# Layer normalisation shared between VectorE and GpSimd at the start of an attention and expert kernel

## What was changed

GpSimd normalises the first three chunks as soon as VectorE has made their `std` (the reciprocal root); VectorE keeps all statistics, the Newton steps and the last chunk's eight tiles. `xn_ready` and `xn_stored` become one semaphore for each chunk. ScalarE copies turned tiles between its roots of the chunks instead of after the last one. The loads are put in another order, and the waits on them split: the identity alone before the first turn, four loads for queries and keys, eight more before the values. The column sums of the weights, and VectorE's part in them, come earlier. Stores of `xn` are awaited where their memory is written again. An unused float16 identity goes. Declarations of semaphores are left out.

```diff
...
@@ -280,7 +282,8 @@
         xv = x.rearrange("(t p) e -> p t e", p=P)
         CH = TILES // 4
         SUM_STORES = ((0, CH), (CH, 2 * CH), (2 * CH, 3 * CH), (3 * CH, TILES - 2), (TILES - 2, TILES))
-        W_LOADS = 14
+        W_LOADS = 8
+        QK_W_LOADS = 4
         W_BLOCK = 4 * DMA
         A_LOADS = 4 * DMA
         B_LOADS = (4 + SHIFTS) * DMA
@@ -291,28 +294,32 @@
 
         @block.sync
         def _(sp):
-            for c in range(4):
+            def load_x(c):
                 sp.dma_start(x_sb[:, c * CH:(c + 1) * CH, :], xv[:, c * CH:(c + 1) * CH, :]).then_inc(x_loaded[c], 16)
-            sp.dma_start(ident[:, :], c_ident).then_inc(w_loaded, 16)
-            sp.dma_start(identh[:, :], c_identh).then_inc(w_loaded, 16)
-            sp.dma_start(heads[:, :], c_heads).then_inc(w_loaded, 16)
+
+            load_x(0)
+            sp.dma_start(ident[:, :], c_ident).then_inc(ident_loaded, 16)
+            load_x(1)
+            sp.dma_start(wqk_sb[:, :, :], w_qk.rearrange("(k p) n -> p k n", p=P)).then_inc(qk_w_loaded, 16)
+            sp.dma_start(bqk_sb[:, :], b_qk).then_inc(qk_w_loaded, 16)
+            sp.dma_start(heads[:, :], c_heads).then_inc(qk_w_loaded, 16)
+            sp.dma_start(ones[:, :], c_ones).then_inc(qk_w_loaded, 16)
+            load_x(2)
+            load_x(3)
             sp.dma_start(wvr_sb[:, :, :], w_vr.rearrange("(k p) n -> p k n", p=P)).then_inc(w_loaded, 16)
             sp.dma_start(bvr_sb[:, :], b_vr.partition_broadcast(P)).then_inc(w_loaded, 16)
-            sp.dma_start(wqk_sb[:, :, :], w_qk.rearrange("(k p) n -> p k n", p=P)).then_inc(w_loaded, 16)
-            sp.dma_start(bqk_sb[:, :], b_qk).then_inc(w_loaded, 16)
             sp.dma_start(wout_sb[:, :, :], w_out.rearrange("(k p) n -> p k n", p=P)).then_inc(w_loaded, 16)
             sp.dma_start(bout_sb[:, :], b_out.partition_broadcast(P)).then_inc(w_loaded, 16)
             sp.dma_start(before[:, :], c_before).then_inc(w_loaded, 16)
-            sp.dma_start(ones[:, :], c_ones).then_inc(w_loaded, 16)
             sp.dma_start(route_c[:, :], c_route.partition_broadcast(P)).then_inc(w_loaded, 16)
             sp.dma_start(tokens[:, :], c_tokens).then_inc(w_loaded, 16)
             sp.dma_start(b1_all[:, :], b1).then_inc(w_loaded, 16)
             sp.dma_start(keys[SHIFT_AT:LOW_END, :, :], c_shift).then_inc(shift_loaded, 16)
 
             for c in range(4):
-                sp.wait_ge(xn_ready, (c + 1) * CH)
+                sp.wait_ge(xn_ready[c], CH)
                 sp.dma_start(xn_rows[0:S, :].rearrange("(t p) e -> p t e", p=P)[:, c * CH:(c + 1) * CH, :],
-                             xn[:, c * CH:(c + 1) * CH, :]).then_inc(xn_stored, 16)
+                             xn[:, c * CH:(c + 1) * CH, :]).then_inc(xn_stored[c], 16)
             sp.wait_ge(zeroed, 2)
             for rows in (xn_rows, sum_rows):
                 sp.dma_start(rows[S:S + 1, :], zero_row[:, :]).then_inc(zeros_stored, 16)
@@ -341,6 +348,8 @@
                     store_parts(nc_, mt)
                 for mt in range(2):
                     store_tiles(nc_, mt)
+            for c in range(4):
+                sp.wait_ge(xn_stored[c], 16)
             for n in range(4):
                 wait(sp, stored[n], S // 512 * STORES[n] * DMA)
             for n in range(2):
@@ -461,7 +470,7 @@
 
         @block.tensor
         def _(pe):
-            pe.wait_ge(w_loaded, W_LOADS * 16)
+            pe.wait_ge(ident_loaded, 16)
 
             def value_half(kt, k):
                 if k == 0:
@@ -474,22 +483,23 @@
 
 
             for n in range(TILES // 2):
-                pe.wait_ge(xn_ready, 2 * n + 2)
+                pe.wait_ge(xn_ready[2 * n // CH], 2 * n % CH + 2)
                 wait(pe, tr_copied, n - 3)
                 for k in range(KH):
                     for u in range(2):
                         last = nc.tensor.transpose(bank(n % 4)[:, (2 * k + u) * P:(2 * k + u + 1) * P],
                                                    xn[:, 2 * n + u, k * P:(k + 1) * P], ident[:, :])
                 last.then_inc(tr_ready, 1)
-                if n == TILES // 4:
+                if n == 4:
                     pe.wait_ge(abs_ready, 2)
                     for mt in range(4):
                         for k in range(KH):
                             last = nc.tensor.matmul(pv[:, mt:mt + 1], wqk_abs[:, k, mt * P:(mt + 1) * P], ones[:, 0:1],
                                                     start=(k == 0), stop=(k == KH - 1))
                     last.then_inc(cols_ready, 1)
-            pe.wait_ge(cols_added, 1)
-            nc.tensor.matmul(pv[:, 4:8], heads[:, :], col_sums[:, :], start=True, stop=True).then_inc(heads_ready, 1)
+                if n == 12:
+                    pe.wait_ge(cols_added, 1)
+                    nc.tensor.matmul(pv[:, 4:8], heads[:, :], col_sums[:, :], start=True, stop=True).then_inc(heads_ready, 1)
 
 
             def qk_item(c, mt):
@@ -506,6 +516,7 @@
                 for mt in range(4):
                     qk_item(c, mt)
 
+            pe.wait_ge(w_loaded, W_LOADS * 16)
             for kt in range(V_FIRST):
                 for k in range(KH):
                     value_half(kt, k)
@@ -680,16 +691,26 @@
         @block.scalar
         def _(act):
 
-            for c in range(4):
+            def roots(c):
                 act.wait_ge(var_ready, c + 1)
                 nc.scalar.activation(std[:, c * CH:(c + 1) * CH], var_eps[:, c * CH:(c + 1) * CH], ACT.Sqrt).then_inc(std_ready, 1)
-            act.wait_ge(w_loaded, W_LOADS * 16)
+
+            def copy_turned(lo, hi):
+                for n in range(lo, hi):
+                    act.wait_ge(tr_ready, n + 1)
+                    nc.scalar.activation(xnT[:, :, n * 2 * P:(n + 1) * 2 * P],
+                                         bank(n % 4).rearrange("p (k s) -> p k s", k=KH), ACT.Copy).then_inc(tr_copied, 1)
+
+            roots(0)
+            roots(1)
+            act.wait_ge(qk_w_loaded, QK_W_LOADS * 16)
             nc.scalar.activation(wqk_abs[:, :, :], wqk_sb[:, :, :], ACT.Abs).then_inc(abs_ready, 1)
             nc.scalar.activation(bqk_abs[:, :], bqk_sb[:, :], ACT.Abs).then_inc(abs_ready, 1)
-            for n in range(TILES // 2):
-                act.wait_ge(tr_ready, n + 1)
-                nc.scalar.activation(xnT[:, :, n * 2 * P:(n + 1) * 2 * P],
-                                     bank(n % 4).rearrange("p (k s) -> p k s", k=KH), ACT.Copy).then_inc(tr_copied, 1)
+            copy_turned(0, 2)
+            roots(2)
+            copy_turned(2, 6)
+            roots(3)
+            copy_turned(6, TILES // 2)
             act.wait_ge(ratio_ready, 1)
             nc.scalar.activation(balance2[:, :], balance[:, 2:4], ACT.Sqrt).then_inc(root_ready, 1)
 
@@ -706,7 +727,8 @@
                                      scale=qk_scale[:, mt:mt + 1]).then_inc(qk_copied, 1)
 
             act.wait_ge(scale_ready, 1)
-            act.wait_ge(xn_stored, 4 * 16)
+            for c in range(2):
+                act.wait_ge(xn_stored[c], 16)
             for mt in range(4):
                 qk_item(0, mt)
             with act.Fori(1, S // 512) as c:
@@ -781,10 +803,18 @@
                 chained(nc.vector.tensor_tensor(newton[:, lo:hi], rstd[:, lo:hi], rstd[:, lo:hi], ALU.mult))
                 chained(nc.vector.tensor_tensor(newton2[:, lo:hi], newton[:, lo:hi], var_eps[:, lo:hi], ALU.mult))
                 chained(nc.vector.tensor_scalar(newton[:, lo:hi], newton2[:, lo:hi], -0.5, 1.5, ALU.mult, ALU.add))
-                chained(nc.vector.tensor_tensor(std[:, lo:hi], rstd[:, lo:hi], newton[:, lo:hi], ALU.mult))
-                for n in range(lo, hi):
-                    nc.vector.tensor_scalar(xn[:, n, :], x_sb[:, n, :], mean_var[:, n, 0:1], std[:, n:n + 1],
-                                            ALU.subtract, ALU.mult).then_inc(xn_ready, 1)
+                ins = nc.vector.tensor_tensor(std[:, lo:hi], rstd[:, lo:hi], newton[:, lo:hi], ALU.mult)
+                ins.then_inc(rstd_ready, 1)
+                dve.wait_ge(rstd_ready, c + 1)
+                if c == 3:
+                    for n in range(lo, hi):
+                        nc.vector.tensor_scalar(xn[:, n, :], x_sb[:, n, :], mean_var[:, n, 0:1], std[:, n:n + 1],
+                                                ALU.subtract, ALU.mult).then_inc(xn_ready[c], 1)
+
+            def column_sums():
+                dve.wait_ge(cols_ready, 1)
+                chained(nc.vector.tensor_tensor(col_sums[:, :], pv[:, 0:4], bqk_abs[:, :], ALU.add))
+                nc.vector.tensor_scalar(col_sums[:, :], col_sums[:, :], 1e-18, None, ALU.add).then_inc(cols_added, 1)
 
             for c in range(4):
                 lo, hi = c * CH, (c + 1) * CH
@@ -802,11 +832,9 @@
                 nc.vector.tensor_scalar(var_eps[:, lo:hi], mean_var[:, lo:hi, 1], EPS, None, ALU.add).then_inc(var_ready, 1)
                 if c:
                     normalise(c - 1)
+            column_sums()
             normalise(3)
 
```

(25 more changed lines are left out.)

## The computation

```python
xn = (x - mean(x)) / sqrt(var(x) + 1e-5)            # over the 256 columns
qkv = (xn @ Wqkv + bqkv)                            # q, k, v per head
out = softmax(q @ k.T / 4) @ v                      # 16 heads, 4096 x 4096 scores each
attn = out @ Wout + bout
expert = argmax(xn @ wr + br)
ffn = (gelu(xn @ w1[expert] + b1[expert]) @ w2[expert] + b2[expert])
return x + attn + ffn
```

## Baseline

| what | value |
|---|---|
| median of 3 runs | 2957.8 us (2953.08 to 2962.84) |
| the profiled execution | 2957.92 us, span 2956.1 us |
| busy over the span | TensorE 2855.2 us, VectorE 2511.7 us, ScalarE 2384.3 us, GpSimd 1102.1 us |
| first turned tile | 22.20 us |
| last tile normalised | 35.03 us |
| first product of the queries | 38.40 us |

### One profiled run, no edit

One profiled execution on the slowest core, in us unless ns is written; L12 is line 12 of the kernel. 1 busy time (PEld: TensorE's weight loads), 2 busy tenths in 40 slices (PEclk: granted clock), 3 DMA queues, 4 the chain that ended last, 5 costly groups with the idle time before them and its releaser, 6 DMA issues.

```text
span 2956.1 us, 102026 instructions
## 1 busy us (share of the span) xinstructions
PE 2855.2 (97%) x26610; PEld 1132.3 (38%) x26610; DVE 2511.7 (85%) x2472; ACT 2384.3 (81%) x4562; POOL 1102.1 (37%) x2872
## 2 busy tenths in 40 slices
PE   6989999999999999999999999999999999899998
PEld 3423333333333333333333333333333333288887
DVE  6689999999999999999999999999999999321111
ACT  5469999999999999999999999999999999712221
POOL 1114444444444444444333333333333333334443
PEclk9979999999999999999999999999999999999999
DMA  7413333333332323333322322222223233265564
GB/s 226 119 34 65 64 64 64 63 63 63 63 63 61 61 62 61 64 64 64 64 64 63 63 63 63 64 61 61 61 62 64 64 64 64 72 232 201 204 208 144
DMA packets 315806, 250.84 MB, mean 85 GB/s; under 512 B 250097, under 2 KB 291319, under 8 KB 297591
## 3 DMA queue, kind: packets, MB, share of 16 engines
q1 hardware_dynamic: 308122, 234.10, 32.8%
q0 software_dynamic: 7648, 16.29, 1.8%
HBM read 186.77 MB, written 31.24 MB: 74 GB/s over the span
## 4 chain that ended last, share of the span: by engine, by line
PE 93%; DVE 3%; issue 2%; DMA 1%; ACT 0%; SPq 0%; POOL 0%; ACTq 0%; POOLq 0%; DVEq 0%
PE pv L556 38%; PE st L529 37%; PE ring L645 5%; PE st L656 5%; PE ring L538 3%; PE ring L498 2%; DVE chunk_max L853 2%; PE ring L621 1%; PE st L470 0%; DVE stats L793 0%; DMA b_sb<-b 0%; PE st L634 0%; DMA wide<-o_rows 0%; ACT big L733 0%; PE ring L481 0%
## 5 line engine op out<-in xcount | busy, mean ns | idle before, releaser
L853 DVE TENSOR_REDUCE chunk_max<-ring 128x1 f32<-128x1024 f32 x2048 | 2377.6, 1218 | 44.5 <-PE ring L538 28.3
L733 ACT ACTIVATE big<-st 128x512 f32<-128x512 f32 x4096 | 2184.2, 599 | 194.6 <-PE st L529 123.2
L556 PE MATMUL pv<-big,v_unit 128*32 128x256 f32 x16384 | 1286.6, 391 | 31.9 <-ACT pv_sb L726 31.6
L529 PE MATMUL st<-queries,keys 51*128 51x512 f16 x4096 | 1269.6, 382 | 12.4 <-issue 10.9
L538 PE MATMUL ring<-keys,queries 48*128 48x512 f16 x4096 | 1267.9, 383 | 5.8 <-DVE chunk_max L853 5.7
L529 PEld LDWEIGHTS st<-queries,keys 51*128 51x128 f16 x4096 | 333.4, 93 | 994.8 <-issue 886.5
L556 PEld LDWEIGHTS pv<-big,v_unit 128*32 128x32 f32 x16384 | 339.9, 108 | 618.7 <-issue 607.3
L1033 POOL TENSOR_TENSOR o_pairs<-o_in 128x256 f32<-128x256 f32 x128 | 93.4, 730 | 782.0 <-DMA o_in<-pv_sb 782.0
L538 PEld LDWEIGHTS ring<-keys,queries 48*128 48x128 f16 x4096 | 341.6, 93 | 67.3 <-issue 57.9
L753 ACT ACTIVATE big<-ring,b_sb 128x256 f32<-128x256 f32 x184 | 77.1, 471 | 241.8 <-PE ring L645 241.7
L990 POOL TENSOR_TENSOR v_unit<-v_all,bvr_sb 128x512 f32 (+1 forms) x128 | 162.6, 1270 | 49.4 <-issue 33.5
(11 more groups left out here) (102 smaller groups left out, 957.5 us busy)
## 6 DMA issues: line engine op xcount, KB each, us to landing
keys<-k_parts SPq DMA_DIRECT2D x256, 256.0 KB
v_all<-w SPq DMA_DIRECT2D x46, 1024.0 KB, 6.7
keys<-k_parts SPq DMA_DIRECT2D x256, 128.0 KB
o_in<-pv_sb SPq DMA_DIRECT2D x1024, 32.0 KB
queries<-max_parts SPq DMA_DIRECT2D x384, 1.0 KB
x_sb<-x SPq DMA_DIRECT2D x4, 1024.0 KB, 9.5
xn_rows<-wide SPq DMA_DIRECT2D x4, 1024.0 KB, 4.5
q_parts<-wide SPq DMA_DIRECT2D x16, 256.0 KB, 2.7
```

Source lines behind the costliest of these rows:

```text
L529: nc.tensor.matmul(st[:, j % STBUFS, :], keys[LOW:LOW_END, t, j * P:(j + 1) * P], queries[LOW:LOW_END, t, :], start=True, stop=True).then_ ...
L556: last = nc.tensor.matmul(pv[c:c + VCOL, lo:hi], v_unit[:, t, j, :], probs[:, j % PBUFS, lo:hi], start=(j < 4 and lo == 0), stop=(j >= KT ...
L733: nc.scalar.activation(probs[:, j % PBUFS, :], st[:, j % STBUFS, :], ACT.Exp, scale=0.25).then_inc(st_taken, 1)
L853: nc.vector.tensor_reduce(chunk_max[:, t, c // NKC, c % NKC:c % NKC + 1], ring[:, c % 2, :, :].rearrange("p a b -> p (a b)"), axis=X_AXIS, ...
```

## On the chip

The edit hardly moved the run time (+0.35%).

The kernel with the change takes 2967.89 us (median of 6 runs, 2964.83 to 2969.81) against 2957.25 us before (6 runs): 1.0035 times as long, 95% interval 1.0023 to 1.0048, so 10.6 us by the medians. The profiled execution took 2967.74 us with a span of 2965.9 us, 9.8 us more than the span before.

A forecast was written before the change was run, and what follows sets the result against it. VectorE was taken to bound the start until the queries' first product; moving 8.0 us of tiles off it ends the copies 9 us earlier, less 1.5 us leaves about 7.5 us: 2950.3 us, range 2945 to 2957.

The forecast's parts named there:

- VectorE sets the pace before the first product: Before the queries' first product: VectorE's row has no gaps from the first chunk on; only last turns, copies and queries follow.
- what is won or lost there goes to the end about one to one: From the queries' first product on: a gain before it reaches the end one to one; nothing else in 2958 us changes.
- A tile on GpSimd takes 0.4 to 0.45 us: GpSimd's normalised tiles: 256 columns should take 0.4 to 0.45 us, from 243 ns for 64 columns and 193 ns for 4.
- GpSimd's eight tiles fit into the 4.54 us that VectorE needs for a chunk: First three chunks: eight GpSimd tiles take 3.5 us, within VectorE's 4.54 us a chunk; GpSimd's last chunk ends near 27.3 us.
- The strongest way to the other side: GpSimd's tiles: two per-column operands make each 1.25 us, 24 end at 45 us, time 2966 us; chance of slower 0.08.
- The turns and copies follow sooner once the loads and waits are split: After the last tiles: turns and copies, not held up by loads, follow 2.6 us behind; copies end near 30.3 us.
- That the last root would hold up nothing: Last chunk before the queries: turns and copies are no longer held up by the last root.
- 1.5 us taken off: Start of the queries: TensorE, in small pieces, may stand at the low clock; some 1.5 us off the 9 us gain.
- VectorE was taken to run undisturbed beside GpSimd: VectorE's row before the queries: three chunks at 4.54 us end near 23.6 us, the last chunk's tiles near 27.7 us.

## Afterwards

### Why the prediction was wrong

The main cause of the slower time: on GpSimd one normalised tile, subtract the mean and multiply by the root, takes 1.23 us, and 24 of them, 29.45 us in a row, end at 44.1 us, 9 us after the point at which VectorE alone had all 32 tiles ready (35.03 us). The first product of the queries moves from 38.40 to 48.81 us, and the time with it, from 2957.25 to 2967.89 us. With the same tiles on GpSimd written as a multiply and an add, whole in their arithmetic, one took 0.54 us and the kernel was faster than before.

Step by step:

- VectorE sets the pace before the first product, and what is won or lost there goes to the end about one to one: the second half held, for moves of this size. The start moved by 10.4 us and the median by 10.6 us. With the subtraction and multiplication by constants the start moved by 5.4 us and the time by 0.13 to 0.32%, 3.8 to 9.5 us. Smaller moves can't be told: with one chunk of four on GpSimd the start was 1.3 us later than with none, and the median 1.5 us lower. One execution with a single operand from memory, its start 7.7 us later than before, took only 2.4 us more than the median before; runs of one kernel spread by 5 to 9 us, so it doesn't decide. The first half failed: GpSimd took VectorE's place as the one that sets the pace.
- A tile on GpSimd takes 0.4 to 0.45 us: this is the step that failed. It was drawn through two rows of GpSimd's tensor_scalar from the attention loop (243 ns for 64 columns, 193 ns for 4). Those rows name the opcode alone; the 243 ns were a multiply-and-add by constants and the 193 ns two multiplications, which only the code tells, and the tile is a subtract-and-multiply. With the tile as multiply and add by constants one lasted 403 ns and they followed each other every 0.37 us, just what a straight line through the two rows gives (403 ns); as subtract and multiply by constants 1.05 us, and 1.23 us with the mean and the root read from memory. So the scaling by width was sound, and the unlike pair of operations cost 0.68 us a tile; the two operands, 0.18 us, were also left out of the estimate.
- GpSimd's eight tiles fit into the 4.54 us that VectorE needs for a chunk: wrong with that, 9.8 us against 4.54 us. VectorE's own row suffered too: it waited 6.34 us for the column sums, held up on TensorE behind the turns of GpSimd's tiles, and 1.01 us for the last root, and ended at 37.84 us, not near 27.7 us. It was still ahead of GpSimd.
- The strongest way to the other side, that the two operands for each token make the tile slow, was priced as 1.25 us a tile, all 24 done at 45 us and 2966 us. It came true nearly to the number: 1.23 us, 44.1 us, 2967.89 us. That GpSimd would be too slow was right, but the size was luck: the operands make up 0.18 us of the tile, the pair of operations 0.68 us, and that was not thought of.
- The turns and copies follow sooner once the loads and waits are split: held for the loads. With all tiles back on VectorE and the rest of the change kept, the first product starts 0.55 us after the last tile instead of 3.4 us, and the kernel takes 0.9986 times the time before (0.9977 to 0.9995). That the last root would hold up nothing failed: it stands behind copies on ScalarE, and VectorE waited 1.01 us for it with the change, and 1.16 us when the tile took 0.37 us.
- 1.5 us taken off because TensorE, working in small pieces, might stand at the low clock when the queries begin: in the kernel with the change it did. The profile prints a granted clock of 1.00 there, but its record has no entry before 49.7 us, and the last twelve turns started every 0.21 us, as they do in the kernel before where 0.50 is recorded, and not every 0.11 us as where 1.00 is. By these spacings the 22 products from 44.16 to 48.81 us lost about 2.2 us, an estimate; they are a part of the 10.4 us, the late tiles the greater one. In the run nearest to the forecast, 0.37 us a tile, TensorE had reached the upper level before the queries, so nothing was lost at the queries. Its first product started at 30.63 us, 7.8 us earlier than before, and one execution took 7.6 us less than the median before, the forecast being 7.5 us. That this agrees is luck in part: VectorE ended at 30.00 us there, not near 27.7 us, after waits of 0.80 us for the column sums and 1.16 us for the last root, which the sum did not have.
- VectorE was taken to run undisturbed beside GpSimd: wrong, though not what decided. Its tiles went from 407 to 523 ns and one small operation of two tensors from 168 to 375 ns, another stayed at 167 ns, its statistics at 413 ns. With one chunk of four on GpSimd this, and waits for x and for the last root, ate nearly all of the 2.67 us that VectorE was spared; the time, 0.9985 times the one before, was that of no sharing at all.

With the same division of the tiles, and GpSimd multiplying by the root and adding the negative product of mean and root, a tile took 0.54 us and the kernel 0.9974 times the time before (0.9964 to 0.9983). That puts the loss on the pair of operations, not on the division of work. How much sharing by itself wins is open: all tiles on VectorE with the rest of the change gave 0.9986, with an interval that overlaps. Whether it is the subtraction itself, its place ahead of the multiplication, or any pair but multiply-and-add that is slow was not tried.

The SBUF — State Buffer page of the Trainium skill (Who interferes with whom) says that GpSimd shares a pair of ports with VectorE's instructions that read two tensors or run in a two-port mode, and that a VectorE instruction with one input outside these modes is not held up. The trace agrees for the statistics (413 ns in both), and for one small operation of two tensors (375 against 168 ns), but another was not lengthened (167 against 166 ns). VectorE's tiles (523 against 407 ns) and a small operation of one tensor (241 against 172 ns) were; whether they ran in a two-port mode no run here shows.

### What to carry to other kernels

Before work is moved to another engine, look up in the code which arithmetic the row used for its price performs there: on GpSimd two tensor_scalars of the same shape took 0.37 and 1.05 us, by their pair of operations alone. An affine normalisation is cheaper there as x times a plus b, with b prepared once for each token, than as (x minus m) times a: 0.54 against 1.23 us a tile here. And an engine that takes over a share has to finish each piece within the time its neighbour needs for the next one; a neighbour's free time is not enough of a check. Where a printed clock matters, hold it against the spacing of like products in stretches whose clock is recorded.

### What the runs showed of the hardware

- GpSimd, tensor_scalar of 128x256 float32: 0.37 us as multiply and add by constants, 1.05 us as subtract and multiply by constants. VectorE makes the subtract-and-multiply tile, operands from memory, every 0.33 us (eight in 2.67 us). The GPSIMD Engine Reference of the Trainium skill (Engine selection) calls GpSimd roughly line-rate for operations of one input; the multiply-and-add agrees with it, the subtract-and-multiply does not, and the measurement decides.
- An operand read from memory for each partition costs GpSimd 0.08 to 0.1 us each in both pairs: 1.05, 1.13 and 1.23 us with none, one and two; 0.37 and 0.54 us with none and two.
- GpSimd's subtract-and-multiply tiles keep their pace beside VectorE's statistics (2.41 us a pair, 2.42 us with VectorE idle) and lose some beside VectorE's own tiles (2.64 and 2.68 us a pair). VectorE's tiles lengthen beside GpSimd (407 to 523 ns), its statistics don't (413 ns in both).
- The 16 small products of the column sums took 3.41 us on TensorE in the kernel after (27.70 to 31.11 us) and 1.84 us in the kernel before. They started every 0.21 and every 0.11 us, the spacings that the turns have where 0.50 and where 1.00 is recorded in the kernel before. So the lower level explains the difference, although 1.00 is printed for them in the kernel after: that trace's record of the clock has no entry before 49.7 us.
